# First stage in another order, edge loads in pairs, first edges and most source indices behind the last table store

### Which function is being tuned?

```python
h = jnp.maximum(_layernorm(x), 0.0)                       # 12500 x 256
msg_in = jnp.concatenate([h[src], edge_attr_64], -1)      # 212500 x 320
agg = segment_sum(msg_in @ W_message, dst, 12500)
z = layer_norm(relu(agg) + h, ln_aggr_scale, ln_aggr_bias)
nodes_out = relu_mlp_skip(z, [W0, W1, W2], [b0, b1, b2])
out = x + layer_norm(h + nodes_out, ln_out_scale, ln_out_bias)
```

### What was edited?

The raw groups that are normalised among the chunks are now five, behind chunks 4, 6, 9, 11 and 12 (before: three, behind chunks 8, 10 and 12). The table work on the destination keys on DVE and ACT moves from the first chunks to the place of the first raw group and on. An edge load covers two groups and waits until the second is free. The first edge loads are issued behind the table's last store, and the source indices come in two parts, of which the larger, with the indices for rounds 2 to 25, is issued behind the parameters. The order of the first x loads and of the moments' steps changes too.

```diff
-        if n < NX - 1 and (NX - n) % 2 == 0 and NX - n <= 6:
+        if n in (4, 6, 9, 11, 12):
             UNITS.append(("raw", sum(kind == "raw" for kind, _ in UNITS)))
...
             def load_edges(k, i, count):
                 sp.wait_ge(group_free, count)
-                sp.dma_start(ring[:, k * G:(k + 1) * G, D:F], edges[0, :, bass.ds((i * RG + k) * G, G), :]
-                             ).then_inc(edges_in[k], 16)
+                sp.dma_start(ring[:, k * G:(k + 2) * G, D:F], edges[0, :, bass.ds((i * RG + k) * G, 2 * G), :]
+                             ).then_inc(edges_in[k // 2], 16)
...
-                if n in (NX - 4, NX - 2):
-                    load_edges((n - NX + 4) // 2, 0, (n - NX + 4) // 2 + 1)
                 if n == NX - 3:
-                    load_src(src_in, RG, NG)
+                    load_src(src_in, RG, 2 * RG)
...
+            load_edges(0, 0, 2)
             sp.dma_start(rows[:, :], row_params.partition_broadcast(P)).then_inc(params_in, 16)
...
-            for k in range(2, RG):
-                load_edges(k, 0, k + 1)
+            load_edges(2, 0, 4)
+            load_src(src_late, 2 * RG, NG)
+            for k in range(4, RG, 2):
+                load_edges(k, 0, k + 2)
...
             with nc.Fori(1, ROUNDS - 1, engines=[mybir.EngineType.SP], hint_back_edge=True) as i:
-                for k in range(RG):
-                    load_edges(k, i, i * RG + k + 1)
+                for k in range(0, RG, 2):
+                    load_edges(k, i, i * RG + k + 2)
                 load_rows(i)
...
-                pe.wait_ge(edges_in[k], (p * ROUNDS + i + 1) * 16)
+                pe.wait_ge(edges_in[k // 2], (p * ROUNDS + i + 1) * 16)
...
-            act.wait_ge(lasts_ready, 1)
-            nc.scalar.activation(blk[:, 1:T + 1], last_i[:, :], ACT.Copy).then_inc(blocks_ready, 1)
             x_root(0)
-            act.wait_ge(dst_in, 16)
-            nc.scalar.activation(dst_f[:, :], dst_i[:, :], ACT.Copy).then_inc(dst_ready, 1)
-            for u in range(1, len(UNITS)):
+            x_to_h(0)
+            x_root(1)
+            for u in range(2, len(UNITS)):
...
-            parts = {0: cast_iotas, 1: check_keys, 3: relative_keys, 4: closing_places, 5: steering}
...
+            x_moments(0)
+            cast_iotas()
+            x_finish(0)
+            parts = {KEYS: shift_lasts, KEYS + 1: check_keys, KEYS + 3: relative_keys, KEYS + 5: closing_places, KEYS + 6: steering}
```

More of the change, by code:

```diff
@@ L49, in build @@
         UNITS.append(("chunk", n))
-        if n < NX - 1 and (NX - n) % 2 == 0 and NX - n <= 6:
+        if n in (4, 6, 9, 11, 12):
             UNITS.append(("raw", sum(kind == "raw" for kind, _ in UNITS)))
+    HOTS = len(UNITS)
     UNITS += [("raw", k) for k in range(sum(kind == "raw" for kind, _ in UNITS), RG)]
-    EARLY = UNITS.index(("raw", 1))
+    KEYS = UNITS.index(("raw", 0))
     WIDE = max(XB, G)
@@ L219, in build @@
         src_in = sem("src_in")
+        src_late = sem("src_late")
         raw_src_in = sem("raw_src_in")
@@ L245, in build @@
         gathered = [sem(f"gathered{q}") for q in range(RG * PAIRS)]
-        edges_in = [sem(f"edges_in{k}") for k in range(RG)]
+        edges_in = [sem(f"edges_in{k}") for k in range(0, RG, 2)]
         group_free = sem("group_free")
@@ L325, in _ @@
             load_src(raw_src_in, 0, RG)
-            load_x(0)
-            load_x(1)
+            for n in range(XS):
+                load_x(n)
             sp.dma_start(last_i[:, :], dst[P - 1:P, :].partition_broadcast(P)).then_inc(last_in, 16)
             sp.dma_start(dst_i[:, :], dst).then_inc(dst_in, 16)
-            for n in range(2, XS):
-                load_x(n)
             for n in range(NX):
@@ L368, in _ @@
             with nc.Fori(1, ROUNDS - 1, engines=[mybir.EngineType.SP], hint_back_edge=True) as i:
-                for k in range(RG):
-                    load_edges(k, i, i * RG + k + 1)
+                for k in range(0, RG, 2):
+                    load_edges(k, i, i * RG + k + 2)
                 load_rows(i)
-            for k in range(RG):
-                load_edges(k, ROUNDS - 1, (ROUNDS - 1) * RG + k + 1)
+            for k in range(0, RG, 2):
+                load_edges(k, ROUNDS - 1, (ROUNDS - 1) * RG + k + 2)
             sp.wait_ge(tables, 1)
@@ L378, in _ @@
                     with nc.sync.Fori(0, ROUNDS) as i:
-                        for k in range(RG):
-                            load_edges(k, i, p * NG + i * RG + k + 1)
+                        for k in range(0, RG, 2):
+                            load_edges(k, i, p * NG + i * RG + k + 2)
                 nc.sync.nop()
@@ L412, in _ @@
             for g in range(RG, NG):
+                if g == 2 * RG:
+                    pool.wait_ge(src_late, 16)
                 pool.wait_ge(group_free, g + 1)
@@ L694, in x_to_h @@
                 op.then_inc(h_ready if kind == "chunk" else raw_ready, 1)
-            act.wait_ge(lasts_ready, 1)
-            nc.scalar.activation(blk[:, 1:T + 1], last_i[:, :], ACT.Copy).then_inc(blocks_ready, 1)
             x_root(0)
-            act.wait_ge(dst_in, 16)
-            nc.scalar.activation(dst_f[:, :], dst_i[:, :], ACT.Copy).then_inc(dst_ready, 1)
-            for u in range(1, len(UNITS)):
+            x_to_h(0)
+            x_root(1)
+            for u in range(2, len(UNITS)):
                 x_root(u)
-                if u == 2:
+                if u == len(UNITS) - 1:
+                    for s in range(XS):
+                        act.wait_ge(h_stored[s], 16 * len(range(s, NX, XS)))
+                    act.dma_start(h_in[:, :], h_blocks[:, 0, :]).then_inc(h_in_in, 16)
+                    act.dma_start(h_late[:, :], h_blocks[:, 0, :]).then_inc(late_in, 16)
+                    act.dma_start(x_late[:, :], x_blocks[:, 0, :]).then_inc(late_in, 16)
+                    act.dma_start(dump, o[:, :]).then_inc(out_stored, 16)
+                x_to_h(u - 1)
+                if u == KEYS:
+                    act.wait_ge(lasts_ready, 1)
+                    nc.scalar.activation(blk[:, 1:T + 1], last_i[:, :], ACT.Copy).then_inc(blocks_ready, 1)
+                    act.wait_ge(dst_in, 16)
+                    nc.scalar.activation(dst_f[:, :], dst_i[:, :], ACT.Copy).then_inc(dst_ready, 1)
+                elif u == KEYS + 1:
                     act.wait_ge(rel_ready, 1)
@@ L710, in _ @@
                                          accum_out=wrong[:, 1:2]).then_inc(wrong_ready, 1)
-                x_to_h(u - 1)
             act.wait_ge(params_in, PARAMS)
             nc.scalar.activation(row_bank[:, :], rows[:, 0:2 * D], ACT.Copy).then_inc(rows_ready, 1)
[L715 to L720, removed]
             x_to_h(len(UNITS) - 1)
@@ L759, in dve_visit @@
             step(nc.vector.bn_stats(stats[:, 1, :], w[:, :]))
+            dve.wait_ge(rows_ready, 1)
             step(nc.vector.tensor_tensor(xb[:, :], x_late[:, :], out_bias, ALU.add))
@@ L963, in x_moments @@
                     dve.wait_ge(x_moments_ready, u - 1)
-                left = [] if u == 0 else list(range(5))
+                left = [] if u <= 1 else list(range(5))
                 for k in range(count):
@@ L969, in x_moments @@
                         op.then_inc(x_stats_ready, 1)
-                    if u >= 1 and k == 0:
-                        x_aggregate(u - 1)
                     if k >= 2 and left:
@@ L975, in x_moments, with x_finish @@
                     x_scale(u - 1, k)
-            def x_finish():
-                x_aggregate(len(UNITS) - 1)
+                x_aggregate(u)
+            def x_finish(u):
                 for k in range(5):
-                    x_scale(len(UNITS) - 1, k)
+                    x_scale(u, k)
             def cast_iotas():
@@ L1050, in first_onehots @@
                 op.then_inc(onehots, 1)
-            parts = {0: cast_iotas, 1: check_keys, 3: relative_keys, 4: closing_places, 5: steering}
[L1054 to L1060, removed]
+            x_moments(0)
+            cast_iotas()
+            x_finish(0)
+            parts = {KEYS: shift_lasts, KEYS + 1: check_keys, KEYS + 3: relative_keys, KEYS + 5: closing_places, KEYS + 6: steering}
+            for u in range(1, len(UNITS)):
+                if u >= HOTS and u < HOTS + AHEAD:
+                    first_onehots(u - HOTS)
                 x_moments(u)
-                if u < EARLY and u in parts:
+                if u in parts:
                     parts[u]()
[L1064 to L1067, removed]
             dve.wait_ge(tables, 1)
-            dve.wait_ge(rows_ready, 1)
             whole_regs = registers(nc.vector, 2)
@@ L1074, in _ @@
             tail = floored(nc.vector, tail_reg, whole_regs[1])
+            x_finish(len(UNITS) - 1)
+            second_layer()
             regs = registers(nc.vector, W - AT)
```

### What did one profiled run look like?

One profiled execution on the slowest core, in us unless ns is written; L12 is line 12 of the kernel. 1 busy time (PEld: TensorE's weight loads), 2 busy tenths in 40 slices (PEclk: granted clock), 3 DMA queues, 4 the chain that ended last, 5 costly groups with the idle time before them and its releaser, 6 DMA issues.

```text
span 3586.5 us, 41741 instructions
## 1 busy us (share of the span) xinstructions
PE 1744.3 (49%) x6722; PEld 1255.9 (35%) x6723; DVE 979.1 (27%) x4118; ACT 399.0 (11%) x1191; POOL 1577.4 (44%) x1645
## 2 busy tenths in 40 slices
PE   0265534644534645535545545446445436347338
PEld 0154423433423423323433423334334324234226
DVE  4732212222222222222222212223213113223215
ACT  3711000101000001000001001101000001001002
POOL 7155535445535435535435435336345335346240
PEclk9887767777767767767767767767677768678669
DMA  7843433333433333433333333333333324324222
GB/s 263 235 120 96 108 82 87 97 93 90 106 82 87 94 92 95 105 81 89 94 93 93 97 82 96 83 87 105 82 94 105 79 69 117 82 76 126 72 76 61
DMA packets 369197, 356.13 MB, mean 99 GB/s; under 512 B 256288, under 2 KB 312672, under 8 KB 369152
## 3 DMA queue, kind: packets, MB, share of 16 engines
q0 software_dynamic: 78576, 214.67, 21.0%
q1 hardware_dynamic: 232672, 88.13, 10.5%
q10 hardware_dynamic: 57904, 52.85, 4.8%
HBM read 329.01 MB, written 26.48 MB: 99 GB/s over the span
## 4 chain that ended last, share of the span: by engine, by line
SPq 52%; issue 36%; PE 5%; another core or an unknown queue 2%; DVE 2%; DMA 1%; ACT 1%; DVEq 0%; ACTq 0%
SPq L365 43%; SPq L303 5%; SPq L318 2%; SPq L304 2%; PE acc_banks L562 1%; PE agg_bank L447 1%; PE agg_bank L452 1%; PE y_bank L435 1%; DMA ring<-h_table 1%; PE z_bank L435 1%; ACT xs L693 0%; PE acc_banks L570 0%; DVE x_stats L967 0%; ACT ring L693 0%
## 5 line engine op out<-in xcount | busy, mean ns | idle before, releaser
L396 POOL DMA_INDIRECT ring<-h_table,src_all x1573 | 1511.7, 961 | 1920.6 <-PE acc_banks L562 1348.8
L562 PE MATMUL acc_banks<-ring,onehot 128*128 128x320 f32 x3322 | 1038.1, 471 | 500.0 <-DMA ring<-h_table 343.6
L562 PEld LDWEIGHTS acc_banks<-ring,onehot 128*128 128x128 f32 x3322 | 688.7, 211 | 824.7 <-issue 610.0
L1091 DVE TENSOR_SCALAR onehot<-iota,dst_rel 128x128 f32<-128x128 f32 x1664 | 370.9, 295 | 959.5 <-PE acc_banks L562 629.9
L435 PE MATMUL z_bank<-uT,wl 128*128 128x128 f32 x784 | 166.0, 379 | 594.8 <-ACT uT L610 578.9
L750 DVE TENSOR_TENSOR visit_rows<-agg_bank,visit_rows 128x256 f32<-128x256 f32 x98 | 41.6, 425 | 1466.0 <-remote 824.1
L610 ACT ACTIVATE uT<-z_bank,fp 128x128 f32<-128x128 f32 x196 | 79.1, 453 | 2662.4 <-remote 1426.7
L435 PEld LDWEIGHTS z_bank<-uT,wl 128*128 128x128 f32 x784 | 146.9, 280 | 621.3 <-ACT uT L610 605.0
L441 PE MATMUL z_bank<-ident,z 128*128 128x128 f32 x196 | 41.5, 296 | 574.6 <-DMA ring<-h_table 570.4
L441 PEld LDWEIGHTS z_bank<-ident,z 128*128 128x128 f32 x196 | 27.6, 149 | 598.8 <-issue 577.0
L447 PE MATMUL agg_bank<-wm,ST 128*128 128x256 f32 (+1 forms) x582 | 184.1, 433 | 50.4 <-issue 50.3
(11 more groups left out here) (168 smaller groups left out, 1063.1 us busy)
## 6 DMA issues: line engine op xcount, KB each, us to landing
ring<-edges SPq DMA_DIRECT2D x208, 256.0 KB
ring<-h_table SPq DMA_DIRECT2D x3072, 1.0 KB
ring<-h_table,src_all POOLq DMA_INDIRECT x1573
xs<-x SPq DMA_DIRECT2D x14, 896.0 KB
h_table<-xs SPq DMA_DIRECT2D x14, 896.0 KB
h_in<-h_table ACTq DMA_DIRECT2D x98, 128.0 KB
visit_rows<-h_table ACTq DMA_DIRECT2D x98, 128.0 KB
visit_rows<-x ACTq DMA_DIRECT2D x98, 128.0 KB
```

The costliest lines, as they stand in the source:

```text
L396: nc.gpsimd.indirect_dma_start(out=ring[:, g % RG * G + j, 0:D], out_offset=None, in_=rows, in_offset=bass.IndirectOffsetOnAxis(ap=src_all ...
L562: return nc.tensor.matmul(acc_of(at), onehot[:, (k % OG) * G + j, :], ring[:, k * G + j, :], start=False, stop=True, skip_group_check=True)
L1091: op = nc.vector.tensor_scalar(onehot[:, ((k + AHEAD) % OG) * G + j, :], iota[:, :], dst_rel[:, bass.ds((g + AHEAD) * G + j, 1)], None, AL ...
```

### How long did it take before?

| | |
|---|---|
| median of 3 runs | 3602.88 us (3601.33 to 3610.31) |
| profiled execution, its own time | 3588.34 us |
| its span | 3586.5 us |
| busy: PE, PE weight load | 49%, 35% |
| busy: GpSimd, DVE, ACT | 44%, 27%, 11% |
| chain that ended last | SyncE's queue 52%, issue 36%, PE 5% |
| of it, the row loads of L365 | 43% |
| HBM traffic over the span | 99 GB/s |

### Did it help?

Change in run time: +0.3%.

The changed kernel took 3611.12 us (median of 42 runs, 3599.82 to 3625.89), the kernel before 3601.75 us (42 runs, 3582.60 to 3619.73). The ratio is 1.003, with a 95% interval of 1.0019 to 1.0041: the change costs 9.4 us, where 36 us of gain were forecast.

A forecast was written before the change was run, and what follows sets the result against it. The prediction took SyncE's never-idle queue to bound the rounds. From 3603 us it took 24 us for paired edge loads and 12 us for the first stage, giving 3567 us, 8 times in 10 between 3538 and 3592.

The forecast's parts named there:

- two raw groups would fill an idle stretch of DVE and ACT: First stage: two raw groups use idle time of DVE and ACT; part of an estimated 12 us gain.
- the key work leaving the first chunks would bring the first store forward: First stage: without key work in the first chunks the first store comes earlier; part of the 12 us.
- edges and parameters would move with the last store: End of first stage: raw groups' edges and the parameters follow the table's last store and move with it; no separate size.
- 1.3 MB leave the way of the last stores: First stage: 1.3 MB of edges and indices no longer stand before the last stores; part of the 12 us.
- 4.2 us a round for four issues fewer at 1.06 us: Rounds, SyncE's queue: pairs remove four of eight edge-load issues; about 2 us kept in 12 rounds, 24 us.
- the rounds with a late last group: Rounds with a visit in their last group: it is freed late, so an estimated half of 24 gain nothing.
- time won ahead of the rows comes back in part as slower rows: Round starts: rows issue at 1.15 us against 0.76 us, so of 4.2 us saved about 2 are kept.
- The way to the other side: Rounds and start: pairs land late, 1 us in each of 24 rounds, plus 10 us at the start; 3637 us; slower: 0.05.
- the first groups start later for want of edges: Start of the rounds: first groups wait for edges, 10 us lost, within the slower case of 3637 us.

### Why was the prediction wrong?

**The main cause.** The new first stage takes longer than the old one instead of less: with it alone, and the edge loads left single, the kernel took 1.0079 times before's time (1.0051 to 1.0107), 28 us more. The pairs alone gained 14 us (0.9961, 0.9942 to 0.998). Together that makes 14 us, and 9.4 us were measured. The new first stage loses by its order of work and a slow stretch together: from about 20 us on (before: 44 us), while GpSimd gathers raw rows, DVE hardly advances, and what the new order leaves for later delays the table's last store by 24.8 us. With plain loads in place of these gathers the same order delays it by 3.6 us.

**The step that failed** was that two raw groups would fill an idle stretch of DVE and ACT; with earlier stores and fewer bytes in their way it was to gain 12 us in the first stage, which lost 28 us. DVE is indeed busy for only 7.9 us between 48 and 94 us. But it did not lack work. While GpSimd issues the gathers of raw rows, one every 1.25 us until 86 us (82 us after the change), the queues of DVE and ACT move on in steps of about 0.7 us, and whatever stands in them then gets through at the same slow pace: 39 instructions of DVE in that stretch before the change, 45 after it. With the 64 gathers replaced by plain loads of as many bytes from ACT's queue, the changed kernel did 213 there and issued the table's last store by 114 us instead of 164 us.

**What the new order does with such a stretch.** What is not done before it must be done behind it, where DVE is busy for 42 of 46 us. Before, DVE did 155 instructions in the first 48 us, the key tables among them; after, 102, without the keys. Ahead of the last store there now stand behind the slow stretch the key tables, some 15 us of DVE, and the work of one chunk and two raw groups more, about 4 us each at the pace of that stretch: 27 us by this count, 24.8 us in the traces.

The count says where the work stands, not what moving a part of it back is worth. That the runs show: with the keys early again the last store is issued 7.4 us earlier, with the raw groups put back as well another 8.2 us, and 9.1 us remain. (Each is read from one trace; two more traces with the old order have that store by 142.9 and 141.7 us instead of 139.8 us, so such differences are good to some 3 us.) In that last kernel, as in all with the new order, the slow pace sets in at 17 to 24 us and not at 44 to 48 us, so DVE has 112 instructions done in the first 48 us and not 155, though it does the keys early in both. There the later load of the keys, behind the first x, costs 3.9 us of idle time by itself, against 2.2 us before. This third part of the loss comes with what else was changed, the order of the first loads, that of the moments' steps or the late edges; which of them, no run shows.

Without the gathers the order costs next to nothing: the last store is issued by 110.6 us in the old order and 114.2 us in the new, and the first row load at 218.1 and 222.2 us. So it is the order and the slow queues together, and neither alone. With the keys put back early the kernel took 1.0004 times before's time instead of 1.003. With the raw groups put back too it took 1.001 times (0.9986 to 1.0034): the earlier last store brought no gain of time that could be told from the noise.

**That the key work leaving the first chunks would bring the first store forward** was right and worth nothing: the first store is issued at 14.4 us instead of 25.1, the fourth at 76.2 instead of 44.0.

**That edges and parameters would move with the last store** was right, against the change: the first row load is issued 29.8 us later, the 24.8 us of the last store and 5 us more behind it.

**That 1.3 MB leave the way of the last stores** came about, but what it gained no run separates. Its price shows in the traces: TensorE has no edges for its first group before 171.6 us (before: 125.9 us), and GpSimd's first gather from the table waits for TensorE to free that group, 15.5 us behind the last store's issue instead of 5.6 us. Of these 10 us some 1 us is left where TensorE's first visit starts.

**The pairs: mechanism right, size off.** SyncE's queue does bound the rounds, and less work in it shortens the kernel. The term that was mis-sized is 4.2 us a round for four issues fewer at 1.06 us. A load of twice the bytes takes longer to issue: in rounds where the last group has no visit, four issues take 7.1 us where eight took 8.5 us, so 1.4 us is saved and not 4.2. With the same four issues and half of the bytes the stretch is 3.0 us. In the rounds with a late last group, 13 of 24, nothing is saved, as the prediction had it for half of them. The mean is 0.5 us a round, 12 us in all, beside 14 us measured and 24 us forecast. That time won ahead of the rows comes back in part as slower rows was right as well: with half of the bytes 48 us less stood in that stretch than with the pairs, and the kernel gained 14 us on them.

**The way to the other side** that was named, pairs that wait or land late, did not occur: with pairs alone the kernel got faster. The other half of it, that the first groups start later for want of edges, did, but behind a last store that was itself late, and it cost about 1 us at TensorE's first visit, not 10. The slow side came from DVE's work ahead of that store.

### What carries over to other kernels?

An idle engine is a place for more work only if it waits for data or for nothing. Where its gaps are multiples of one step, with instructions of unchanged length between them, its queue is slow, and work moved there displaces other work. Such a stretch is left thin by doing as much as possible ahead of it, or by changing what goes on beside it, here the gathers on GpSimd's queue.

Where the issue of DMAs is the bottleneck, count bytes before merging issues: if issue time goes by what is loaded, half as many of twice the size save little. Measure one large issue first.

### What did the runs show of the hardware?

While GpSimd's indirect gathers stream, the queues of SyncE and DVE can fall to steps of about 0.7 us; ACT then does 13 instructions in 46 us, and 80 with the gathers replaced. In the rounds of the kernel before the chain of waits shows SyncE change over, some 3 us after a pause of the gathers began at 873.1 us:

```profile
874.46 0.69 SPq L365
875.14 0.70 issue
875.91 0.23 SPq L365
...
877.27 0.23 SPq L365
877.68 0.23 SPq L365
```

A row load takes 1.4 us with its register steps on the one side and 0.41 us on the other. GpSimd gathers again from 880.93 us, and the steps of 0.7 us are back from 882.27 us. They end once more at 891.03 us, when the last of these gathers has just ended (890.83 us). This accounts for the slow row loads at a round's start, by coincidence in time alone: no run took the gathers out of the rounds. The Trainium skill, page "SBUF — State Buffer", section "SBUF: two separate sides", tells of the opposite direction: some DVE operations hold GpSimd off writing its descriptors, and its DMAs start late. That is not what the slow stretch shows: there the gathers keep to one in 1.25 us and DVE's instructions to their lengths, and it is the queues that slow down, SyncE's too. Ahead of it, in the kernel before, a few gathers do last longer, 2.05, 1.50 and 2.12 us instead of 0.95 us, each beside a key operation of 1.9 us on DVE, and there DVE is fast. What couples them no run here shows. Nor do they show why the slowing sets in at 17 to 24 us in the kernels with the new order and at 44 to 48 us in those with the old, though GpSimd gathers raw rows from 3 us on in all of them.
